# Query parts of an attention loop: copied out of PSUM by ScalarE, split by GpSimd from SBUF

**Profiler page.** The page is one execution under the profiler, slowest core; times in us unless marked ns, Lnnn a source line. Parts: engine busy times, 40 slices in busy tenths (PEclk is TensorE's granted clock), DMA queues, the critical chain, the costliest instruction groups (busy, mean ns, idle before and its releaser), DMA issues.

```text
span 1036.8 us, 28070 instructions
## 1 busy us (share of the span) xinstructions
PE 976.6 (94%) x10846; PEld 841.4 (81%) x10846; DVE 872.3 (84%) x1647; ACT 806.7 (78%) x1254; POOL 581.6 (56%) x968
## 2 busy tenths in 40 slices
PE   4789999999999999999999999999999977999997
PEld 3688888898889888988988898889888965787775
DVE  4689989998999899989998898999899985556674
ACT  5589889998899899989988899999999964433321
POOL 4445645565566556655665566566555764456522
PEclk9889999999999999999999999999999989999998
DMA  4099989999999999889999999999899992000100
GB/s 126 1 179 201 173 171 191 203 184 184 189 196 190 187 193 199 182 184 206 197 167 184 191 203 171 201 201 179 180 170 211 195 185 72 1 23 19 40 21 20
DMA packets 594193, 159.98 MB, mean 154 GB/s; under 512 B 580880, under 2 KB 593808, under 8 KB 594064
## 3 DMA queue, kind: packets, MB, share of 16 engines
q1 hardware_dynamic: 594064, 158.23, 80.6%
HBM read 13.47 MB, written 2.10 MB: 15 GB/s over the span
## 4 chain that ended last, share of the span: by engine, by line
PE 65%; DVE 23%; POOL 4%; issue 3%; ACT 2%; DMA 2%; SPq 0%; POOLq 0%; DVEq 0%
PE scores L738 10%; PE scores L740 8%; PE scores L739 8%; DVE prob L1402 7%; DVE scores L1394 6%; PE latent L764 5%; PE latent L766 4%; PE latent L765 4%; PE shared L645 4%; PE scores L645 3%; PE shared L646 3%; PE shared L647 3%; PE scores L647 3%; PE scores L646 3%; DVE negmax L1397 2%
## 5 line engine op out<-in xcount | busy, mean ns | idle before, releaser
L1402 DVE TENSOR_TENSOR prob<-prob 128x640 f16<-128x640 f32 (+7 forms) x384 | 375.2, 977 | 0.0
L1070 ACT ACTIVATE prob<-scores,negmax 128x640 f32<-128x640 f32 (+7 forms) x384 | 330.4, 860 | 30.7 <-DVE negmax L1397 15.4
L1007 ACT ACTIVATE prob<-prob 128x640 f16<-128x640 f32 (+7 forms) x384 | 309.9, 807 | 27.1 <-DMA probT<-prob 2.1
L738 PE MATMUL scores<-kT_hi,q_hi 128*128 128x512 f32 (+2 forms) x688 | 273.6, 398 | 2.8 <-DVE kT_lo L1323 1.4
L1394 DVE CUSTOM_DVE_ANT_0 scores<-scores,mask 128x640 f32<-128x640 f32 (+7 forms) x256 | 219.9, 859 | 50.9 <-PE scores L740 50.9
L764 PE MATMUL latent<-v_hi,probT 128*128 128x65 f16 x2176 | 243.8, 197 | 5.2 <-DMA probT<-prob 5.0
L764 PEld LDWEIGHTS latent<-v_hi,probT 128*128 128x128 f16 x2176 | 197.1, 97 | 55.1 <-issue 31.9
L740 PE MATMUL scores<-kT_hi,q_lo 128*128 128x512 f32 (+2 forms) x688 | 241.4, 351 | 0.0
L739 PE MATMUL scores<-kT_lo,q_hi 128*128 128x512 f32 (+2 forms) x688 | 240.6, 350 | 0.0
L765 PE MATMUL latent<-v_lo,probT 128*128 128x64 f16 x2176 | 240.3, 192 | 0.0
L766 PE MATMUL latent<-v_hi,probT 128*128 128x65 f16 x2176 | 239.0, 193 | 0.0
(11 more groups left out here) (202 smaller groups left out, 1803.5 us busy)
## 6 DMA issues: line engine op xcount, KB each, us to landing
probT<-prob SPq DMA_TRANSPOSE x384, 3.8
out_T<-L_attn_x SPq DMA_DIRECT2D x4, 512.0 KB, 5.7
wqn<-L_attn_wq SPq DMA_DIRECT2D x8, 256.0 KB, 4.1
wo_sb<-L_attn_wo SPq DMA_DIRECT2D x16, 128.0 KB, 2.8
x_res<-L_attn_x SPq DMA_DIRECT2D x4, 512.0 KB, 4.0
out<-result SPq DMA_DIRECT2D x8, 256.0 KB, 2.1
wqr<-L_attn_wq SPq DMA_DIRECT2D x16, 64.0 KB, 3.1
w_int<-L_ffn_wq_down SPq DMA_DIRECT2D x2, 352.0 KB, 5.3
```

Source lines behind the costliest of these rows:

```text
L738: pe.matmul(dst, qh, kh, start=True, stop=False)
L1007: return act.activation(dst, src, ACT.Copy, **kw)
L1070: act.activation(prob[:, g % PROB_SLOTS, 0:w], scores[:, g % SCORE_SLOTS, st["first"]:st["first"] + w], ACT.Exp, bias=negmax[:, r, part:pa ...
L1402: dve.tensor_tensor(split_of(g, 1), prob[:, g % PROB_SLOTS, 0:w], split_of(g, 0), ALU.subtract)\
```

**Old kernel.**

- median of 3 runs: 1037.07 us (1037.06 to 1038.52)
- the profiled execution: 1038.6 us, span 1036.8 us
- granted TensorE clock, mean: 0.984
- busy share of TensorE, VectorE, ScalarE, GpSimd over the span: 94%, 84%, 78%, 56%
- busy share of the same, 450 to 550 us: 98.4%, 92.0%, 91.1%, 59.5%

**Reference program.**

```python
q = (x @ wq.T).reshape(B, S, N_HEADS, QK_HEAD)
q_nope, q_pe = (q[..., :NOPE], q[..., NOPE:])
q_pe = apply_rope(q_pe, cos, sin)
...
q_lat = jnp.einsum('bshd,hdc->bshc', q_nope, wkv_b_h[:, :NOPE])
kv_cache = rmsnorm(kv_lat, kv_norm_w)
scores = (jnp.einsum('bshc,btc->bsht', q_lat, kv_cache) + jnp.einsum('bshr,btr->bsht', q_pe, k_pe)) * SCALE
...
attn = jax.nn.softmax(scores, axis=-1)
out_lat = jnp.einsum('bsht,btc->bshc', attn, kv_cache)
```

**Modification.** ScalarE copies the turned queries out of `shared` as float32 into `qn`, over the rows they were turned from. GpSimd then makes `q_hi` (a multiplication by one, rounded on output) and `q_lo` (a subtraction) from `qn`. TensorE's next use of `shared` waits for ScalarE's copy, not for `q_lo`. VectorE's subtraction goes away in the loop; the first unit is split as before. ScalarE's copy of a later projection into the same `qn` slot waits for GpSimd's split.

```diff
+            def split_queries(slot, n):
+                pool.wait_ge(s["q_hi_ok"], n)
+                flat = qn[:, slot].rearrange("p a b c -> p (a b c)")
+                chained(pool.tensor_tensor(q_hi[:, slot], flat, one[:, 0:1].to_broadcast([P, 512]), ALU.mult))
+                pool.tensor_tensor(q_lo[:, slot], flat, q_hi[:, slot].bitcast(F32), ALU.subtract)\
+                    .then_inc(s["q_lo_ok"], 1)
...
+                        elif what == "turn_query":
+                            split_queries(i % 2, p * UNITS + i + 1)
...
                             turn_query(j % 2)
-                            reader = [("q_lo_ok", p * UNITS + j + 1)]
+                            reader = [("q_hi_ok", p * UNITS + j + 1)]
...
             def take_queries(slot, n):
                 act.wait_ge(s["projected"], n)
+                if n > 2:
+                    act.wait_ge(s["q_lo_ok"], n - 2)
                 copy(qn[:, slot].rearrange("p a b c -> p (a b c)"), shared[:, :]).then_inc(s["qn_ok"], 1)
+
+            def take_turned_queries(slot, n):
+                act.wait_ge(s["q_turned"], n)
+                copy(qn[:, slot].rearrange("p a b c -> p (a b c)"), shared[:, :]).then_inc(s["q_hi_ok"], 1)
...
                 elif what == "turn_query":
-                    high_queries(j % 4, p * UNITS + j + 1)
+                    take_turned_queries(j % 2, p * UNITS + j + 1)
...
-                        if what == "turn_query":
-                            low_queries(j % 4, p * UNITS + j + 1)
-                        elif what == "absorb":
+                        if what == "absorb":
                             take_absorbed(p + 2)
```

**After the run.** The kernel needs nearly the same time, 0.33% more.

| | before | changed |
|---|---|---|
| median of 20 runs each | 1037.32 us (1033.13 to 1041.8) | 1040.89 us (1038.31 to 1043.89) |
| ratio to before | | 1.0033, 95% interval 1.0021 to 1.0046 |
| span of the profiled execution | 1036.8 us | 1037.0 us |

The change made the kernel slower by 0.33%. The two profiled executions happen to differ by only 0.2 us, so they are read for where time moved, not for the total.

What follows compares the result with a forecast made beforehand. TensorE, VectorE and ScalarE were taken as 90% or more busy, no single one with much room. VectorE's 43 us less 19 us left 24 us relief; 15 us counted as gain: 1037 - 15 = 1022 us, range 1009 to 1036.

Steps and rivals of the forecast that it cites:

- A charge of 0.3 us a unit, 19 us in all, for GpSimd's disturbing VectorE: Attention loop: VectorE's 128x1024 low part takes 1.51 us beside GpSimd's work, 1.22 us otherwise; charged 0.3 us a unit, 19 us.
- A gain of 15 us left over from the bank's early release and VectorE's relief after that charge: Attention loop: TensorE gains little beyond its bank wait, some freed time becomes waits for exponentials; 15 us of gain counted.
- VectorE still relieved by 24 us: Attention loop: VectorE loses 43 us of subtractions in 63 of 64 units; against the 19 us charge, 24 us of relief remain.
- The two new instructions fit GpSimd's idle gap, and their results are needed only four steps later: GpSimd's pair, 2.9 us a unit, fits its 3.4 us gap ahead of the rotation; results needed about four steps later.
- TensorE no longer waits for the bank until VectorE has subtracted: Attention loop: TensorE's wait for the shared bank goes, 12.9 us over 700 us, about 20 us over the attention with pieces.
- The way named as the strongest to a slower time: GpSimd's gap overflows, rotation and totals come a microsecond late, doubled contention eats VectorE's relief: 1043 us; slower given 0.13.

**Why the prediction was wrong.**

The time forecast was 1022 us, with 1009 to 1036 as the range and 13% for a slower kernel. It came to 1040.89 us against 1037.32, 0.33% slower. **The main cause is that VectorE's low part of the probabilities, which reads two tensors from SBUF, and a GpSimd instruction that reads SBUF do not run together: GpSimd's two new instructions a unit lengthened the low parts from 375.2 to 432.0 us in sum, more than the 43 us of subtractions that VectorE gave up.** Of the 56.8 us, 55.2 us fall on low parts that began while one of the two ran. With GpSimd held about as long at the same place by fills, which read nothing, the low parts took 378.1 us and the kernel 1030.22 us, 0.74% faster than before. That is 1.07% or 11 us between the changed kernel and the same without the reads. A second cause is one late result at the start of the loop, worth 0.43%.

The Trainium skill, SBUF — State Buffer, section "Who interferes with whom", states that a VectorE instruction with two SBUF inputs contends with a GpSimd instruction that reads SBUF, and not with one that only writes it. Its section "Summary: rules for kernel authors" states that the second of the two to issue is blocked until the first finishes. The traces agree on each count: a low part took 2.16 us in place of 1.22 us beside the subtraction, with its end 1.08 us after GpSimd's, and 1.23 us beside the fills.

Step by step:

- **A charge of 0.3 us a unit, 19 us in all, for GpSimd's disturbing VectorE: the step that failed.** It measured 0.9 us a unit, 56.8 us. The 0.3 us was one low part that ran 1.51 us beside short instructions of GpSimd, read as a slowdown. It was a wait for the end of one of them, so its size goes with the length of GpSimd's instruction and the number of low parts that meet one. The new instructions take 1.04 and 1.26 us without disturbance, and in one unit read closely two low parts met them, for 0.42 and 0.94 us. The kernel before had the sign: its like-sized subtraction on the weights took 1.26 us at its shortest and 1.89 us in the median. The prediction took the 1.89 us as its duration; each of the seven that ran longer than 1.26 us began while a low part ran.
- **A gain of 15 us left over from the bank's early release and VectorE's relief after that charge: too large as well.** That counts 34 us before the charge. With the split cut to 8 of 512 columns, so that only release and relief were left, the kernel took 1026.83 us, 0.97% or 10 us below before. So the 15 us would have been missed even with no disturbance at all. Once VectorE has less to do, it waits for TensorE's scores (65.8 us against 50.9 us).
- **VectorE still relieved by 24 us: wrong in sign.** It is busy for 18.7 us more. Not all of that work is paid in time: against the kernel with fills the low parts are 53.9 us longer in sum and the time 11 us, while VectorE's waits for scores are 16.0 in place of 58.6 us from 150 to 850 us.
- **A start that was not in the sum.** The first split that moved stands behind the next unit's rotation in GpSimd's queue, and its `q_lo` is needed at once: TensorE waited 4.95 us there, in place of 1.41 us, and started 3.1 us later than before. With this one split left to ScalarE and VectorE the kernel took 1037.0 us, level with before (ratio 0.999, 0.9975 to 1.0005). The difference of the two ratios is 0.43%, uncertain by about 0.2%, so it is about the size of the measured loss.
- **The two new instructions fit GpSimd's idle gap, and their results are needed only four steps later: nearly.** Of GpSimd's wait ahead of the rotation 28.8 us of 185.8 are left, and after the start TensorE waited for `q_lo` about once in a pair of heads, for 1.2 us at most.
- **TensorE no longer waits for the bank until VectorE has subtracted: right.** The 12.9 us of that wait have no counterpart after.
- **The way named as the strongest to a slower time** was an overflowing gap, with VectorE waiting for the totals, and doubled contention; it gave 1043 us. That came near: the contention was three times the charge, and VectorE's wait for the totals rose from 5.2 to 13.0 us. With fills in place of the reads that wait was 6.2 us, so most of its growth came with the reads. The wait at the start was not in it.

The balance, if the terms add, which was not tested with both taken away at once: without the reads, and without the start, the move gains 1.17% (0.74 + 0.43). The reads give back 1.07% and the start 0.43%, which leaves the measured loss of 0.33%. The gain is worked out as the remainder, not measured alone; the split of 8 columns, which still lost 1.7 us at the start, measured 0.97%. Adding a like pair of GpSimd instructions to the kernel before, with nothing taken away, cost 0.98%, close to the 1.07%; how much of it went through GpSimd's queue was not told apart. Within these terms lies a loss of 2.1 us over the last 23 of 384 low parts. There one wait of VectorE for a total, behind GpSimd's splits of the output map, grew from 0.29 to 2.37 us. It was 1.67 us with fills and 0.29 us with the split of 8 columns, so GpSimd's being held made it, and not the reads alone.

**What to carry to other kernels.**

Before work is moved from VectorE to an idle GpSimd, look at how many SBUF tensors the VectorE instructions in that stretch read. Here a GpSimd instruction with SBUF inputs held up each low part, with its two inputs in SBUF, that began beside it until it ended, so the price was the rest of GpSimd's instruction, not a share of bandwidth. Check also the first and the last use of what is moved, where an engine's queue is in another order than in the middle of the loop: here one wait at the start was worth about as much as the whole loss.

**What was not expected of the hardware.**

- A 128x1024 low part beside a GpSimd subtraction that began 0.2 to 0.3 us earlier ended 1.08 us after it in both kernels read (2.16 and 2.09 us, against 1.22 us alone).
- The exclusion works both ways: GpSimd's 128x512 subtraction took 1.26 us at the start, where no low part ran beside it, and 1.54 us in the mean, and a rotation step of 0.46 us undisturbed took up to 1.45 us.
- Maxima with one PSUM input (1.22 us) did not change beside GpSimd, nor did the low parts beside its fills (1.23 us).
